# Graph network with two mixtures of experts: the second experts on rows sorted by expert, and every step of a node block in a slot of its own

## Chip, cores and metric

One core of one Trainium2 chip runs the whole network as one program. The metric is the device time of one execution in microseconds (us).

## What is computed

Four stages follow each other, each added to x (2500 nodes, 256 features, fp32) after a layer norm: a relational graph convolution over 40000 edges sorted by target node, six two-of-six experts of three layers, an edge attention with 8 heads and a feed-forward layer of 1024, and eight experts of which each node uses two. The last two are one stage of the program, and the change lies there:

```python
# attention: q[dst] . (k[src] + edge part), softmax over each node's edges, weighted v[src]
x = x + alpha * attn_out
xn = _layernorm(x, ln2_g, ln2_b)
x = x + beta * (gelu(xn @ W1 + b1) @ W2 + b2)
...
# second experts on tokens = layernorm(x), 8 experts, top 2
rw, re = top_k(softmax(tokens @ router_w.T), 2); rw = rw / rw.sum(-1)
combine = zeros((N, 8)).at[arange(N)[:, None], re].set(rw)
out = tokens
for e in range(8):
    h = gelu(tokens @ w1[e] + b1[e]); y = h @ w2[e] + b2[e]
    out = out + combine[:, e:e+1] * y
```

## The kernel before

The nodes are 20 tiles of 128 (NT; 2560 rows, NP), and ten node blocks of two tiles (NC, BC). The edges are 79 groups (NG) of four tiles of 128. Engines run their own instruction streams, and semaphores join them.

**The earlier stages.** The first stage fills tables in DRAM with zeros (L733 to L738). The second, `stage_sums_experts`, gathers rows of a table for every edge tile (POOL, L1058), sums them by node with matmuls (L1346) and runs the first experts. SP (SyncE, which issues the plain loads and stores) serves both.

**`stage_attention` (L1594)** has one list of events, made by `order1` (L1576), that every engine walks through, each doing its part of an event. It is made of 86 slots. Slot i works on edge group i: POOL gathers the keys and values of the group's edges (L1716, four gathers of 128 rows a group, into a ring of nine groups); PE makes the queries (L2063) and the edge features (L2070) of the next group in `slotB`; DVE adds the features to the keys (L1731), multiplies by the queries (L1736), reduces to scores (L1742) and, seven groups later (LAG = 7), weighs the values (L1818); PE sums the weighted values by node in `slotA` (L2086 to L2089). Every fourth slot carries the softmax of four groups.

**Node blocks.** Block b starts at slot 8b + 17, when its nodes' sums are in DRAM, and `SEGMENTS` gives it ten pieces, one a slot between `slotA` and `slotB`: the division (`attention`), the output projection (L2158), the layer norms, the feed-forward layer (`f`, L2171, and `y`, L2180), the router (`logits`, L2202, then `gates` on DVE, L876 to L912), and all eight experts on all tokens: `A` (L2195, four matmuls of 128x256, which the trace counts as eight instructions, as with every fp32 matmul here; then two gelus on ACT, L2046) and `C` (L2222, four more, then `sum_expert` on DVE, L1944, which scales by the gate and adds). So 80 times A and C in all. Steps in one piece that feed each other run one behind the other in the same slot.

**Weights.** `g.mw1` and `g.mw2`, 16 loads of 256 KB (L2267), are resident; SP issues them at the start of the stage. The output is stored per block (L2291). In slots 78 to 85 no new edge group comes, and block 9 and what is left of block 8 run after slot 85.

```python
    start = [(NG // NC + 1) * (b + 1) + LAG + 2 if slots else 8 * b + 1 for b in range(NC)]
```

## Time and profile before

| what | us |
|---|---|
| three runs: median (lowest to highest) | 2085.09 (2082.07 to 2085.62) |
| profiled execution, own time | 2082.03 |
| its span, first to last instruction | 2080.0 |
| PE busy, DVE busy, ACT busy, POOL busy in it | 1745.8, 964.7, 576.7, 661.2 |

The attention stage takes from about 968 us to the end of the span. The profiled execution's own time stands 2.0 us above its span and 3.1 below the median of the three runs. Busy times are shares of the whole span; what a change in one stage is worth has to be read from that stage.

### The profile page before, as it was taken

The numbers are of one execution on the slowest core, as the hardware profiler recorded it, in microseconds if no ns is written. First come the engines' busy times: TensorE is split into PE (matmuls) and PEld (weight loads), VectorE is DVE, ScalarE is ACT, GpSimd is POOL, SyncE is SP. The second block draws the span as 40 slices with busy tenths as digits, with TensorE's granted clock in tenths as the row PEclk, the third lists the DMA queues.
The fourth block names the chain that finished last, engine by engine and source line by source line (L and its number), as shares of the span: only waits on it lengthen the run. The fifth ranks groups of instructions, "written<-read, shape, count | busy, mean of one in ns | idle before, by whom it ended". The sixth has DMA issues, their size and how long they took to land.

```text
span 2080.0 us, 22190 instructions
## 1 busy us (share of the span) xinstructions
PE 1745.8 (84%) x6787; PEld 1053.2 (51%) x6787; DVE 964.7 (46%) x2222; ACT 576.7 (28%) x1334; POOL 661.2 (32%) x650
## 2 busy tenths in 40 slices
PE   3899487999999899973278999999999989999875
PEld 1455122444445445542143666666666666666654
DVE  5432152133243333343276756666657666664221
ACT  2111002223122122310022424333433444342231
POOL 0000475475453540003345433333334334310000
PEclk9999678999999999985556999999999999999897
DMA  6233885474553642115657544544545545421000
GB/s 221 97 132 139 277 221 141 107 191 117 132 155 96 175 114 71 36 56 181 231 143 212 147 132 137 154 137 131 154 124 150 138 134 146 126 74 32 17 6 8
DMA packets 181022, 269.96 MB, mean 130 GB/s; under 512 B 24513, under 2 KB 140181, under 8 KB 178325
## 3 DMA queue, kind: packets, MB, share of 16 engines
q1 hardware_dynamic: 140693, 144.84, 22.5%
q0 software_dynamic: 40192, 123.51, 21.5%
q8 instruction: 60, 0.98, 0.2%
q14 instruction: 77, 0.63, 0.1%
HBM read 196.20 MB, written 72.06 MB: 129 GB/s over the span
## 4 chain that ended last, share of the span: by engine, by line
PE 38%; DVE 6%; ACT 3%; SPq 2%; issue 2%; DMA 2%; DVEq 0%
PE att_psR L2195 8%; PE att_psR L2222 7%; PE att_psG L2089 6%; PE att_psR L2171 4%; PE att_psR L2180 3%; PE att_psE L2070 2%; PE att_psQ L2063 1%; SPq L2267 1%; PE att_psG L2088 1%; DMA att_eft<-in_eft 1%; PE att_psR L2158 1%; DVE att_stat L1853 1%; PE att_psR L2135 1%; PE att_psR L2214 1%; PE att_psG L2086 1%
## 5 line engine op out<-in xcount | busy, mean ns | idle before, releaser
L1716 POOL DMA_INDIRECT att_kv<-table_kv,g_srcI x314 | 336.0, 1070 | 721.9 <-PE att_psG L2089 463.5
L1058 POOL DMA_INDIRECT ex_hg<-table_h,z_idx x314 | 309.8, 987 | 245.0 <-PE ex_psG L1346 164.0
L2195 PE MATMUL att_psR<-att_t,g_mw 128*128 128x256 f32 x640 | 183.7, 438 | 18.6 <-ACT att_t L2041 18.6
L1346 PE MATMUL ex_psG<-ex_hg,ex_oh 128*42 128x256 f32 x628 | 182.1, 414 | 17.8 <-DMA ex_hg<-table_h,z_idx 10.7
L2089 PE MATMUL att_psG<-att_kv,att_oh 128*42 128x264 f32 x628 | 190.4, 431 | 1.2 <-DVE att_kv L1818 0.7
L1731 DVE TENSOR_TENSOR att_kv<-att_kv,att_epb 128x1024 f32<-128x1024 f32 x79 | 96.3, 1219 | 149.1 <-ACT att_epb L1999 146.7
L2195 PEld LDWEIGHTS att_psR<-att_t,g_mw 128*128 128x128 f32 x640 | 135.2, 218 | 49.0 <-issue 28.5
L702 PE MATMUL tab_psH<-e_u,tab_xT 128*128 128x512 f32 x320 | 146.0, 609 | 8.6 <-DVE e_u L506 8.6
L2222 PE MATMUL att_psR<-g_mw,att_h 128*128 128x256 f32 x640 | 149.9, 382 | 0.0
L2222 PEld LDWEIGHTS att_psR<-g_mw,att_h 128*128 128x128 f32 x640 | 122.6, 192 | 20.3 <-issue 3.3
L1944 DVE SCALAR_TENSOR_TENSOR att_acc<-att_psR,att_gate,att_acc 128x256 f32<-128x256 f32 x160 | 69.9, 478 | 134.9 <-PE att_psR L2222 134.9
L1346 PEld LDWEIGHTS ex_psG<-ex_hg,ex_oh 128*42 128x42 f32 x628 | 63.5, 123 | 135.5 <-issue 82.9
L2063 PE MATMUL att_psQ<-att_qw,att_ohT 126*128 126x256 bf16 x316 | 56.1, 307 | 89.1 <-DMA att_eft<-in_eft 72.5
L1373 PE MATMUL ex_psC<-e_experts,ex_h 128*128 128x256 f32 x480 | 120.8, 409 | 8.9 <-DVE ex_acc L1195 8.9
L1266 ACT ACTIVATE ex_h<-ex_psH,g_cols 128x512 f32<-128x512 f32 x120 | 81.6, 686 | 147.1 <-PE ex_psH L1360 147.1
L2046 ACT ACTIVATE att_h<-att_psR,g_cols 128x256 f32<-128x256 f32 x160 | 67.2, 471 | 182.1 <-PE att_psR L2195 172.3
L2089 PEld LDWEIGHTS att_psG<-att_kv,att_oh 128*42 128x42 f32 x628 | 66.5, 126 | 100.2 <-issue 69.6
L1373 PEld LDWEIGHTS ex_psC<-e_experts,ex_h 128*128 128x128 f32 x480 | 97.5, 206 | 32.0 <-issue 17.1
L1195 DVE SCALAR_TENSOR_TENSOR ex_acc<-ex_psC,ex_gate,ex_acc 128x256 f32<-128x256 f32 x120 | 52.0, 477 | 129.1 <-PE ex_psC L1373 129.1
L1360 PE MATMUL ex_psH<-ex_h,e_experts 128*128 128x512 f32 x240 | 110.0, 600 | 0.3 <-ACT ex_h L1266 0.3
L1360 PE MATMUL ex_psH<-ex_xT,e_experts 128*128 128x512 f32 x240 | 109.7, 600 | 0.0
L1279 ACT COPY ex_part<-ex_psG 42x256 f32<-42x256 f32 x79 | 28.9, 365 | 270.5 <-PE ex_psG L1346 262.2
(305 smaller groups left out, 2454.0 us busy)
## 6 DMA issues: line engine op xcount, KB each, us to landing
table_h<-tab_hs SPq DMA_DIRECT2D x20, 1024.0 KB, 3.8
att_eft<-in_eft SPq DMA_DIRECT2D x79, 128.0 KB
ex_db<-table_dst SPq DMA_DIRECT2D x79, 126.0 KB
table_ohT<-ex_ohT SPq DMA_DIRECT2D x79, 126.0 KB
att_ohT<-table_ohT SPq DMA_DIRECT2D x79, 126.0 KB
table_oh<-ex_oh SPq DMA_DIRECT2D x79, 84.0 KB
att_oh<-table_oh SPq DMA_DIRECT2D x79, 84.0 KB
table_x<-e_x SPq DMA_DIRECT2D x10, 512.0 KB, 5.1
```

The source lines that it names most:

```text
L702: ins = nc.tensor.matmul(psH[:, c % 4, :], xT[:, b % 2, k, q * P:(q + 1) * P], Wr[:, k, j * 512:(j + 1) * 512], start=(k == 0), stop=(k == ...
L1058: nc.gpsimd.indirect_dma_start(hg[:, t % RING0, :], None, d.h[:, :], bass.IndirectOffsetOnAxis(ap=g.idx0[:, t:t + 1], axis=0)).then_inc(go ...
L1266: nc.scalar.activation((h1 if what == "A" else h2)[:, e % 2, o, :], psH[:, n % 3, :], ACT.Relu, bias=vec(g, "eb1" if what == "A" else "eb2 ...
L1346: ins = nc.tensor.matmul(psG[0:WG, 0:D], oh[:, i % 3, t % TP, :], hg[:, t % RING0, :], start=(t % TP == 0), stop=last)
L1360: ins = nc.tensor.matmul(psH[:, n % 3, :], w[:, e, k, o * P:(o + 1) * P], x[:, k, :], start=(k == 0), stop=(k == DK - 1))
L1373: ins = nc.tensor.matmul(psC[:, q, :], h2[:, e % 2, k, q * P:(q + 1) * P], g.w3[:, e, k, :], start=(k == 0), stop=(k == DK - 1))
L1716: nc.gpsimd.indirect_dma_start(kv[:, t % (RINGC * TP), H:H + 2 * D], None, d.kv[:, :], bass.IndirectOffsetOnAxis(ap=g.srcI[:, t:t + 1], ax ...
L1731: nc.vector.tensor_tensor(k, k, epb[:, i % 2, :, :].unsqueeze(2).to_broadcast([P, TP, H, DH]), ALU.add).then_inc(s.added, 1)
L2089: ins = nc.tensor.matmul(out[0:WG, :], oh[:, i % 3, t % TP, :], kv[:, t % (RINGC * TP), 0:H * VW], start=(t % TP == 0), stop=end)
L2171: ins = nc.tensor.matmul(out[:, 0:CB], g.f1[:, k, e * P:(e + 1) * P], t1[:, k, :], start=(k == 0), stop=(k == DK - 1))
L2195: ins = nc.tensor.matmul(out[:, c * CB:(c + 1) * CB], g.mw1[:, e, k, c * P:(c + 1) * P], t3[:, k, :], start=(k == 0), stop=(k == DK - 1))
L2222: ins = nc.tensor.matmul(out[:, q * D:(q + 1) * D], h1[:, n % 3, k, q * P:(q + 1) * P], g.mw2[:, e, k, :], start=(k == 0), stop=(k == DK - 1))
```

## The change

The stage keeps its 86 slots, and three things are new.

**1. Slots.** The tables `EARLY`, `LATE1` and `LOADS1` replace `SEGMENTS`: block b starts at slot 8b + 18, and every step of it on each engine has its own slot, 19 in all, so DVE's and ACT's part of a step lies a slot or more behind PE's, and the next matmuls a slot behind that. The eight `f` are two slots of four, and `y` is one step of 16 matmuls (L2446) in one bank, a slot later. In each slot PE makes the edge features of the next group at the start of `slotA` and no longer behind the queries; the input buffers go from two to three.

**2. Sorted rows.** The blocks form three parts of 8, 8 and 4 node tiles (`PARTS1`). Of a part the ranks of its rows by expert are made (`rank`: two matmuls with a triangle and with ones; `ranks`: some 25 small DVE operations in a chain); POOL scatters each node's row twice, to the place of either expert, into a table in DRAM (`scatter`, 2 of 128 rows a tile); and the table is worked through in tiles of 128 rows that each belong to one expert. With n node tiles there are 2n + 7 such tiles, whatever the choices: 23, 23 and 15. A tile is `T` (two transposes), `A1` (four matmuls, 128 columns) and `Y` (two matmuls, 256 columns), each a step apart, with its row load (128 KB), its own expert's weights (two loads of 256 KB, chosen by a register) and its result's store (128 KB). POOL then gathers each node's two results (`G`), and DVE adds them, scaled, to the block's base, which was kept in DRAM and is loaded again (`sum`). The output is stored per node tile. The weights are no longer resident: part 0 has three buffers of its own; parts 1 and 2 have eight that lie in the ring of keys and values, so the first of their loads waits for the last sums.

**3. Zeros.** The tables of sorted rows (61 x 128 KB) are zeroed in the second stage, by SP, ahead of its `load_nodes`.

Part 0's 23 tiles come one a slot in slots 63 to 85. Part 1's ranks are at slot 89, its tiles two a step from 91 on; part 2's ranks follow in 105 and 106. From slot 86 on there are no edges any more, and a "slot" is only a place in the order.

```diff
-INS = 2
+INS = 3
...
+                        sp.wait_ge(s.filled, 1)
+                        for table in d.sorted1:
+                            n = table.shape[0] // P
+                            sp.dma_start(table.rearrange("(t p) c -> p t c", p=P), zero[:, :].unsqueeze(1).to_broadcast([P, n, D])).then_inc(s.zeroed, 16)
...
+PARTS1 = ((0, 1, 2, 3), (4, 5, 6, 7), (8, 9))
+EARLY = {0: (("att", 0),), 4: (("u", 0),), 5: (("xn", 0),), 10: (("yx", 0),), 11: (("n3", 0),), 14: (("gate1", 0),), 15: (("gate2", 0),),
+         17: (("mix", 0),)}
+LATE1 = {1: (("turnA", 0),), 3: (("wo", 0),), 4: (("std", 0),), 6: (("turnN", 0),), 7: tuple(("f", e) for e in range(FK // 2)),
+         8: tuple(("f", e) for e in range(FK // 2, FK)), 9: (("y", 0),), 10: (("std3", 0),), 12: (("turnX", 0),), 13: (("logits", 0),),
+         14: (("exp", 0),), 16: (("gateT", 0), ("bias", 0))}
+LOADS1 = {-1: (("loado", 0),), 3: (("loadu", 0),), 5: (("loadx", 0),), 18: (("keep", 0),)}
...
+RATE1 = 1.0
+WS, WT = 3, 8
...
-    start = [(NG // NC + 1) * (b + 1) + LAG + 2 if slots else 8 * b + 1 for b in range(NC)]
+    period = NG // NC + 1
+    start = [period * (b + 1) + LAG + 3 if slots else period * b + 1 for b in range(NC)]
...
+    for p, blocks in enumerate(PARTS1):
+        first, scatter, work, last, out = part_events(p, range(blocks[0] * BC, (blocks[-1] + 1) * BC), E1)
+        i = start[blocks[-1]] + STEPS1
+        put(late, i - 1, first)
+        put(early, i, [("ranks", p, 0)])
+        end = p == len(PARTS1) - 1
+        while scatter:
+            put(late, i, [scatter.pop(0) for _ in range(len(scatter) if i >= slots else min(2, len(scatter)))])
...
+        put(late, i, [("dispatched", p, 0)])
+        i = max(i + 1, free)
+        owed = 0.0
+        while work:
+            owed += 99.0 if end else RATE1 if i < slots else 2.0
+            while work and owed >= 1.0:
+                put(late, i, work.pop(0))
+                owed -= 1.0
...
+        free = i
+        put(late, i, [("returned", p, 0)])
+        pairs = last[:2]
+        for g_, s_ in zip(last[2:] + [None, None], out):
+            pairs += [s_] + ([g_] if g_ else [])
+        while pairs:
+            put(late, i, [pairs.pop(0) for _ in range(min(len(pairs), 4 if i < slots else 99))])
+            i += 1
...
-                            pool.wait_ge(s.summed, i - RINGC + 1)
+                def gather_group(i):
+                    for t in tiles(i):
                         nc.gpsimd.indirect_dma_start(kv[:, t % (RINGC * TP), H:H + 2 * D], None, d.kv[:, :],
...
+                    for what, b, e in order:
+                        if what == "slotA" and RINGC <= b + 2 < NG:
+                            pool.wait_ge(s.summed, b + 2 - RINGC + 1)
+                            gather_group(b + 2)
+                        if what == "scatter":
+                            for j in range(2):
+                                t = e - token_tiles(b)[0]
+                                nc.gpsimd.indirect_dma_start(d.sorted1[b][:, :], bass.IndirectOffsetOnAxis(ap=pos[:, b, j, t:t + 1], axis=0),
+                                                             n3[:, e // BC % N3, e % BC, :], None).then_inc(scattered[b], 16)
+                        if what == "G":
+                            for j in range(3):
+                                pool.wait_ge(yb_free[j], 16 * len(range(j, tile_no(b, many(b)), 3)))
+                            t, n = e - token_tiles(b)[0], sum_of[b, e]
+                            for j in range(2):
+                                slot = (2 * n + j) % YG
+                                if 2 * n + j >= YG:
+                                    pool.wait_ge(s.out_ready, n - YG // 2 + 1)
+                                nc.gpsimd.indirect_dma_start(yg[:, slot, :], None, d.y1[b][:, :],
+                                                             bass.IndirectOffsetOnAxis(ap=pos[:, b, j, t:t + 1], axis=0)).then_inc(yg_got[slot], 16)
...
+                    if b >= N3:
+                        old = next(n for n, blocks in enumerate(PARTS1) if b - N3 in blocks)
+                        dve.wait_ge(scattered[old], 32 * len(token_tiles(old)))
...
+                    nc.vector.tensor_tensor(K[:, of, :, at:at + BC].rearrange("p e t -> p t e"), r.k[:, 0, :, :], r.k[:, 1, :, :], ALU.add).then_inc(s.K_ready, 1)
...
+                    go(nc.vector.tensor_reduce(count, total.rearrange("p (e t) -> p e t", e=E1), AX.X, ALU.add))
+                    go(nc.vector.tensor_tensor_scan(G8[:, 0:w], none8[:, 0:w], total, 0.0, ALU.add, ALU.add))
+                    go(nc.vector.tensor_tensor(G8[:, 0:w], G8[:, 0:w], total, ALU.subtract))
...
+                    go(nc.vector.tensor_tensor(sel[:, 0, 0:mt, :], end.unsqueeze(1).to_broadcast([P, mt, E1]),
+                                               tio[:, 0:mt].unsqueeze(2).to_broadcast([P, mt, E1]), ALU.is_le))
...
+                                               ten[:, 0:mt].unsqueeze(2).to_broadcast([P, mt, E1]), ALU.is_equal))
...
+                    nc.vector.tensor_copy(yb[:, m_ % 3, :], psR[:, bank["Y", p, n], 0:D]).then_inc(s.y1_ready, 1)
...
+                    dve.wait_ge(acc_got[n % AG], 16 * (n // AG + 1))
+                    for j in range(2):
+                        slot, before_ = (2 * n + j) % YG, (2 * n + j) // YG
+                        dve.wait_ge(yg_got[slot], 16 * (before_ + 1))
+                        if j == 1:
+                            dve.wait_ge(s.half_summed, n + 1)
+                        ins = nc.vector.scalar_tensor_tensor(out=at, in0=yg[:, slot, :], scalar=mm[:, tile, j:j + 1], in1=at, op0=ALU.mult, op1=ALU.add)
+                        ins.then_inc(s.half_summed if j == 0 else s.out_ready, 1)
...
+                    if i + 1 < NG:
+                        features(i + 1)
...
                         queries(i + 1)
-                        features(i + 1)
...
+                            out = take("y", b, 0)
                             for q in range(BC):
-                                ins = nc.tensor.matmul(out[:, q * D:(q + 1) * D], h[:, e % 4, q * P:(q + 1) * P], g.f2[:, e, :], start=False, stop=(e == FK - 1 and q == BC - 1))
+                                for f in range(FK):
+                                    if q == 0:
+                                        pe.wait_ge(s.h_ready, b * FK + f + 1)
+                                    ins = nc.tensor.matmul(out[:, q * D:(q + 1) * D], h[:, f, q * P:(q + 1) * P], g.f2[:, f, :], start=(f == 0), stop=(f == FK - 1))
+                            ins.then_inc(s.y_made, 1)
...
+                            for at, w in ((0, tri), (256, ones)):
+                                ins = nc.tensor.matmul(out[:, at:at + E1 * n].rearrange("p (e t) -> p e t", e=E1), w[:, :], K[:, b, :, 0:n], start=True, stop=True)
+                            ins.then_inc(s.ranked, 1)
...
+                            pe.wait_ge(xd_got[n % 3], 16 * (n // 3 + 1))
+                            for k in range(DK):
+                                ins = nc.tensor.transpose(out[:, k * P:(k + 1) * P], xd[:, n % 3, k * P:(k + 1) * P], g.ident[:, :])
+                            ins.then_inc(s.x_turned, 1)
...
+                            sem_no, times, w = weights_at(b, e)
+                            pe.wait_ge(ws_got[sem_no], 32 * (times + 1))
+                            for o in range(DK):
+                                for k in range(DK):
+                                    ins = nc.tensor.matmul(out[:, o * P:(o + 1) * P], w[:, 0, k, o * P:(o + 1) * P], xdT[:, n % 2, k, :],
+                                                           start=(k == 0), stop=(k == DK - 1))
+                            ins.then_inc(s.a1_made, 1)
...
+                            w = weights_at(b, e)[2]
+                            for k in range(DK):
+                                ins = nc.tensor.matmul(out[:, 0:D], h1[:, n % 2, k, :], w[:, 1, k, :],
+                                                       start=(k == 0), stop=(k == DK - 1))
+                            ins.then_inc(s.y1_made, 1)
...
-                        sp.wait_ge(s.ep_made, i - INS + 1)
+                        sp.wait_ge(s.q_ready, i - INS + 1)
...
+                    sem_no, times, at = weights_at(p, n)
+                    if times:
+                        sp.wait_ge(s.y1_made, tile_no(p, n) + 1 - (WS if p == 0 else WT))
+                    if p == 1 and n == 0 and not redo:
+                        sp.wait_ge(s.summed, NG)
+                    expert = sp.value_load(te[0:1, p, n:n + 1], min_val=0, max_val=E1 - 1)
+                    for j, w in enumerate((d.mw1, d.mw2)):
+                        sp.dma_start(at[:, j, :, :], w[ds(expert, 1), :, :].rearrange("a (k p) o -> p (a k) o", p=P)).then_inc(ws_got[sem_no], 16)
...
-                        for w_sb, w in ((g.mw1, d.mw1), (g.mw2, d.mw2)):
-                            for e in range(E1):
-                                sp.dma_start(w_sb[:, e, :, :], w[e].rearrange("(k p) o -> p k o", p=P)).then_inc(g.weights1, 16)
...
+                        if what == "ranks":
+                            sp.wait_ge(s.te_ready, b + 1)
+                            for n in range(WS if b == 0 else WT):
+                                load_weights(b, n)
+                        if what == "dispatched":
+                            sp.wait_ge(scattered[b], 32 * len(token_tiles(b)))
+                            for n in range(3):
+                                load_sorted(b, n)
+                        if what == "T" and e >= 1 and e + 2 < many(b):
+                            load_sorted(b, e + 2)
+                        if what == "Y":
+                            if e >= 1:
+                                keep_output(b, e - 1)
+                                if e - 1 + (WS if b == 0 else WT) < many(b):
+                                    load_weights(b, e - 1 + (WS if b == 0 else WT))
```

**On PE in a middle slot.** Before, the rows of one slot with sums, experts, output projection, queries and features (`att_psG` are the sums, `att_psR` the block's steps, `att_psQ` and `att_psE` queries and features):

```order
L2089 MATMUL att_psG<-att_kv,att_oh 42x264 x3
L2088 MATMUL att_psG<-att_part,g_follow 1x264
L2089 MATMUL att_psG<-att_kv,att_oh 42x264
L2195 MATMUL att_psR<-att_t,g_mw 128x256 x4
L2222 MATMUL att_psR<-g_mw,att_h 128x256 x12
L2158 MATMUL att_psR<-g_wo,att_t 128x256 x4
L2063 MATMUL att_psQ<-att_qw,att_ohT 128x256 x4
L2070 MATMUL att_psE<-g_we,att_eft 128x32 x4
L2124 MATMUL att_psT<-att_part,g_follow 1x264
```

Now, a slot of part 0's experts (`att_ws` holds the weights of its tiles, `att_xd` the sorted rows):

```order
L2336 MATMUL att_psE<-g_we,att_eft 128x32 x4
L2355 MATMUL att_psG<-att_kv,att_oh 42x264 x3
L2354 MATMUL att_psG<-att_part,g_follow 1x264
L2355 MATMUL att_psG<-att_kv,att_oh 42x264
L2464 MATMUL att_psR<-g_ident,att_gate 8x128 x2
L2470 MATMUL att_psR<-g_mb,att_gateT 128x256 x2
L2438 MATMUL att_psR<-att_t,g_f 128x256 x8
L2485 MATMUL att_psR<-g_ident,att_xd 128x128 x2
L2495 MATMUL att_psR<-att_xdT,att_ws 128x128 x4
L2504 MATMUL att_psR<-att_ws,att_h 128x256 x2
L2328 MATMUL att_psQ<-att_qw,att_ohT 128x256 x4
```

The features stand ahead of the sums, 16 expert matmuls became two transposes and six matmuls of one tile, and the matmuls of `f` stand two for each of four banks with no dependent step behind them.

**On DVE behind the last slot.** Now, from the last node block's normalisation through part 0's sums (L2180) to the router of block 7 (L866 and on), on which part 1's ranks wait:

```order
L2019 RECIPROCAL att_rstd<-att_std 128x2
L2022 TENSOR_SCALAR att_n<-att_u,att_mv,att_rstd 128x256 x2
L2180 SCALAR_TENSOR_TENSOR att_acc<-att_yg,att_mm,att_acc 128x256 x16
L866 COPY att_r_p<-att_psR 128x16
L870 TENSOR_REDUCE att_mm<-att_r_p 128x2
L872 TENSOR_TENSOR att_r_p<-att_r_p,att_mm 128x16
L877 TENSOR_REDUCE att_mm<-att_r_p 128x2
L884 RECIPROCAL att_mm<-att_mm 128x2
L886 TENSOR_TENSOR att_r_p<-att_r_p,att_mm 128x16
L877 TENSOR_REDUCE att_mm<-att_r_p 128x2
```

Part 0's 16 additions, which wait for POOL's gathers, stand ahead of the router that part 1 needs; before, neither gathers nor ranks existed, and a block's sums followed its own router.

**On PE behind the last slot.** Now, from part 1's ranks (L2478) to its first tiles (`att_kv` is the place of the weights now):

```order
L2438 MATMUL att_psR<-att_t,g_f 128x256 x8
L2478 MATMUL att_psR<-att_K,att_tri 128x64
L2478 MATMUL att_psR<-att_K,att_ones 128x64
L2464 MATMUL att_psR<-g_ident,att_gate 8x128 x2
L2470 MATMUL att_psR<-g_mb,att_gateT 128x256 x2
L2438 MATMUL att_psR<-att_t,g_f 128x256 x8
L2446 MATMUL att_psR<-g_f,att_h 128x256 x16
L2402 MATMUL att_psR<-g_ident,att_n 128x128 x4
L2485 MATMUL att_psR<-g_ident,att_xd 128x128 x4
L2495 MATMUL att_psR<-att_xdT,att_kv 128x128 x4
L2425 MATMUL att_psR<-g_wo,att_t 128x256 x4
L2485 MATMUL att_psR<-g_ident,att_xd 128x128 x2
L2495 MATMUL att_psR<-att_xdT,att_kv 128x128 x4
L2504 MATMUL att_psR<-att_kv,att_h 128x256 x2
```

Between part 1's ranks and its first tile stand only steps of block 9; the same engine then alternates tiles with that block's steps.

## Rows read from the trace of the kernel before

**Rows 1.** The page's 40 slices of the span: granted clock and DMA share
```profile
PEclk9999678999999999985556999999999999999897
DMA  6233885474553642115657544544545545421000
```

**Rows 2.** Windows: stretch, length, busy us of each engine, clock, DMA share, GB/s
```profile
967.70:1019.60 51.90, 5.15 (x25) 4.57 (x26) 8.04 (x9) 2.28 (x10) 33.61 (x36) 0.50 1.00 337
1019.60:1055.30 35.70, 20.90 (x88) 16.10 (x88) 24.96 (x31) 8.16 (x31) 0.00 (x0) 0.50 0.17 49
1055.30:1138.40 83.10, 67.86 (x252) 33.23 (x252) 58.63 (x85) 18.56 (x80) 48.62 (x44) 0.66 0.72 206
1138.40:1672.90 534.50, 492.61 (x2341) 348.02 (x2342) 350.33 (x677) 213.69 (x563) 194.56 (x180) 0.94 0.50 140
1672.90:1853.20 180.30, 165.98 (x796) 117.56 (x795) 117.79 (x231) 68.54 (x185) 58.64 (x54) 0.95 0.46 129
1853.20:1935.30 82.10, 74.22 (x310) 49.17 (x308) 35.39 (x90) 29.53 (x66) 0.00 (x0) 0.92 0.08 23
1935.30:2063.00 127.70, 96.86 (x394) 78.71 (x393) 35.52 (x116) 36.20 (x65) 0.00 (x0) 0.88 0.04 11
```

**Rows 3.** Timeline at the stage's start: start us, us, engine, line, operation, count
```profile
984.83 20.63 SPq L2267 DMA_DIRECT2D g_mw<-in_mw  x13
992.24 0.95 POOL L1716 DMA_INDIRECT att_kv<-table_kv,g_srcI  x1 [0.30 <-issue]
...
1019.57 1.03 PE L2063 MATMUL att_psQ<-att_qw,att_ohT 126*128 126x256 bf16 x4 [37.03 <-DMA att_eft<-in_eft]
```

**Rows 4.** Windows in the second stage, where the zeros go now
```profile
245.00:265.00 20.00, 10.85 (x37) 3.53 (x36) 7.72 (x36) 1.10 (x3) 15.12 (x17) 0.74 0.74 208
265.00:285.00 20.00, 15.62 (x58) 5.51 (x56) 11.03 (x56) 1.46 (x4) 15.43 (x16) 0.91 0.92 225
```

**Rows 5.** Timeline of PE in a middle slot
```profile
1407.34 0.60 PE L2063 MATMUL att_psQ<-att_qw,att_ohT 126*128 126x256 bf16 x4
1407.78 0.98 PE L2070 MATMUL att_psE<-g_we,att_eft 65*128 65x32 f32 x8
...
1408.91 1.53 PE L2089 MATMUL att_psG<-att_kv,att_oh 128*42 128x264 f32 x6
...
1411.72 0.36 PE L2106 MATMUL att_psT<-g_ident,att_lnew 1*128 1x1 f32 x2
1412.00 1.99 PE L2195 MATMUL att_psR<-att_t,g_mw 128*128 128x256 f32 x8
1413.83 1.89 PE L2222 MATMUL att_psR<-g_mw,att_h 128*128 128x256 f32 x8
...
1421.33 0.63 PE L2135 MATMUL att_psR<-g_ident,att_n 128*128 128x128 f32 x4 [2.15 <-DVE att_n L1876]
1421.79 0.60 PE L2063 MATMUL att_psQ<-att_qw,att_ohT 126*128 126x256 bf16 x4
```

**Rows 6.** The same timeline, matmuls behind a wait
```profile
1441.42 3.63 PE L2171 MATMUL att_psR<-att_t,g_f 128*128 128x256 f32 x8 [1.20 <-ACT att_t L2031]
```

**Rows 7.** Groups of instructions by line: busy us, mean ns of one
```profile
L1731 DVE TENSOR_TENSOR att_kv<-att_kv,att_epb 128x1024 f32<-128x1024 f32 x79 | 96.3, 1219 | 149.1 <-ACT att_epb L1999 146.7 <-DMA att_kv<-table_kv,g_srcI 2.4
L1944 DVE SCALAR_TENSOR_TENSOR att_acc<-att_psR,att_gate,att_acc 128x256 f32<-128x256 f32 x160 | 69.9, 478 | 134.9 <-PE att_psR L2222 134.9
```

**Rows 8.** DMA issues and landing: KB each, us; first the gathers of L1058
```profile
DMA to landing us min/median/max: 2.7/4.0/8.5
g_mw<-in_mw SPq DMA_DIRECT2D x16, 256.0 KB, 12.5
e_u<-table_agg SPq DMA_DIRECT2D x5, 512.0 KB, 4.1
```

**Rows 9.** Timeline of DVE: first and last of the router's chain, block 9
```profile
1950.64 0.17 DVE L876 COPY att_r_p<-att_psR 128x16 f32<-128x16 f32 x1 [6.84 <-PE att_psR L2202]
...
1956.07 0.17 DVE L912 TENSOR_TENSOR att_gate<-att_r_k 128x16 f32<-128x16 f32 x1
```

More of the change, by code:

```diff
@@ new lines, with sorted_tiles, part_events @@
+LOADS1 = {-1: (("loado", 0),), 3: (("loadu", 0),), 5: (("loadx", 0),), 18: (("keep", 0),)}
+STEPS1 = 16
+PT1 = BC * max(len(p) for p in PARTS1)
+MT1 = 2 * PT1 + E1 - 1
+RATE1 = 1.0
+YG = 4
+AG = 5
+N3 = 5
+WS, WT = 3, 8
+RANKS = 18
+SLOW = ("wo", "y", "logits", "bias", "rank")
+def sorted_tiles(n, experts):
+    return 2 * n + experts - 1
+def part_events(p, tiles, experts):
+    first = [("rank", p, 0)]
+    scatter = [("scatter", p, t) for t in tiles]
+    n = sorted_tiles(len(tiles), experts)
+    work = []
+    for k in range(n + 2):
+        step = []
+        if k < n:
+            step.append(("T", p, k))
+        if 0 <= k - 1 < n:
+            step.append(("A1", p, k - 1))
+        if 0 <= k - 2 < n:
+            step.append(("Y", p, k - 2))
+        work.append(step)
+    last = [("G", p, t) for t in tiles]
+    out = [("sum", p, t) for t in tiles]
+    return first, scatter, work, last, out
@@ L1693, in tiles, with many @@
+        def many(p):
+            return sorted_tiles(len(token_tiles(p)), E1)
+        LASTP = len(PARTS1) - 1
+        assert redo or all(stored_by(b) > DONE_AFTER[b] for b in range(NC))
         def tiles(i):
@@ L2827, in program @@
         g.f2 = m.sb("f2", [P, FK, D])
-        g.mw1, g.mw2 = (m.sb(f"mw{j}", [P, E1, DK, D]) for j in range(2))
         stage_attention(nc, d, g, False)
```

540 lines of the change are left out of this document (358 added, 182 removed), and 9 rows, old and new, of the table SEGMENTS.

## The prediction

> **What bounds the kernel now.** I read the windows first. In the 45 middle slots, the stretch of 534.5 us [rows 2], PE is busy 492.61 us, 10.95 of the 11.88 us of a slot, at a clock of 0.94; DVE is busy 350.33, or 7.79 a slot, and the DMA share is 0.50. So PE sets that stretch. Three other stretches are not PE's: the first 87.6 us of the stage, where DMA is full and then PE at half clock waits (the first two of [rows 2]); slots 8 to 17 (83.1 us), with no block yet, where PE's records fill 67.86 us only because the clock is 0.66; and the tail behind slot 85 (127.7), where steps wait for each other. The page's slices show the same order: half clock around 970 us, 0.9 and more from 1140 on [rows 1].
>
> The timeline of one slot then prices PE's work by the starts of neighbouring instructions [rows 5]: queries 0.44 (1407.34 to 1407.78), sums 2.56 with the attention's features at 0.81, an A 1.83 (1412.00 to 1413.83), four transposes 0.46 (1421.33 to 1421.79). With the softmax's pieces the edge part comes to about 4.28 a slot. A and C together are 3.45, so a block's 8 pairs are 27.6, or 3.45 a slot; the block's other steps (projection, `f`, `y`, transposes, router) are 19.1, or 2.4 a slot. That adds up to 10.1 at full clock, which the 10.95 at 0.94 fits.
>
> **The change, part by part**, against the span of 2080.0.
>
> *Zeros.* 61 tables' tiles of 128 KB are 8.0 MB. At the 337 GB/s that the fullest stretch moved [rows 2] they take 24 us. Their place in the second stage has DMA shares of 0.74, then 0.92 [rows 4], so little of it hides, and the stage's gathers queue behind. I take +20 (8 if the quarter that is free absorbs the most, 30 if SP's own issue delays the loads as well).
>
> *Start of the stage.* 51.9 us at 337 GB/s are 17.5 MB, of which 4.2 MB are the resident weights; their issue holds SP from 984.83 for 20.63 us, and the inputs of the third group land behind them, so PE waits 37.03 us until 1019.57 [rows 3]. Without them 13.3 MB need 39.4 us, to 1007; the slots that now run at 5.1 us each after 1019.6 (seven in 35.7) run beside the gathers, and two of them are left behind: slot 8 starts at 1018 instead of 1055.3. POOL's three new iotas ahead of its gathers cost about 2. Together -35 (-27, if POOL's 36 gathers at 0.95 + 0.30 us [rows 3] set the pace; -40, if nothing is left of it).
>
> *Slots 8 to 17.* The features no longer stand between the queries and the sums' end, so ACT and DVE get them earlier. Of the 8.31 us of a slot DVE works 5.86 [rows 2]; L1731 alone, 1.219 us [rows 7], opens its chain. I close over a third of that gap: 7.4 a slot, -9 (0 to -15).
>
> *The 45 middle slots.* 16 `sum_expert` at 478 ns [rows 7] go from each block, 0.96 a slot, so DVE has 6.9 of work; PE has 4.28 + 2.4 = 6.7. Neither fills a slot, and what a slot takes lies above both. A slot with light steps should take the 7.4 above, 1.0 for DVE's part of the block, and 0.2 for a clock between 0.66 and 0.94: 8.6, five of eight slots. The `f` slots have 4.28 + 3.46 on PE and the `y` slot 4.28 + 6.9; I give them 9.5, 10.5 and 12. Eight slots are 75, a slot 9.3, and 45 of them 418: -116. The ends are 8.0 a slot (-175; DVE's work and one wait) and 10.3 (-71; see the rivals). Part 0's `ranks`, 25 operations in a chain at the 0.21 of the router's chain [rows 9], stop DVE for about 6 once: +6.
>
> *The 15 slots after that* carry one tile each: two transposes 0.23, `A1` half an A's columns 0.92, `Y` the same, together 2.07 on PE, and 768 KB of traffic (weights, rows, result) that the DMA share of 0.46 [rows 2] has room for. PE's 8.7 then exceeds DVE's 6.9; I take 9.8 a slot instead of 12.0, -33 (-15 to -50).
>
> *Slots 78 to 85* have no new groups; 8.75 instead of 10.26, -12 (-20 to +5).
>
> *The tail*, from the end of slot 85. Part 0's last results need 12 us to reach DRAM, and its 16 gathers go at 1.25 each with 4.0 to land [rows 3, 8]: 36 until DVE's last sum. Only then does DVE come to block 7's router, 5.6 us [rows 9], and `ranks`, 5.3 with PE's two matmuls: 47.5 until positions are known. 16 scatters are 20 more, landing and loading 2.7 each: the first tile at 73. A tile costs PE 2.07, and its 768 KB cost 2.33 at 337 GB/s; I take 2.4. So 23 of them are 55, block 8's and 9's steps between them another 20 and the clock 4: 152. Storing (3), 16 gathers and sums (24): 179. `ranks` of part 2, 4, eight scatters 10, landing and loading 5.4: 198. 15 tiles with the pipe's ends are 41, and 4 for the clock: 243. Storing, eight gathers, the last sums and the last store 19, and SP, which issues about five transfers a tile, 6 more: 268 in place of 127.7, +140 (110 if block 9's steps hide in the waits for transfers; 190 if the landings are nearer 8.5 or the 12.5 that weights took under load [rows 8]).
>
> Behind a wait, eight matmuls of the feed-forward step took 3.63 us [rows 6] where the same count takes 1.89 in the stream [rows 5]; yet the tail of before, with many waits, held a mean clock of 0.88 [rows 2], and so I price the tail's tiles at nearly full clock. The Trainium skill, "TensorE: Matmul & The Clock Gate", section "Loop structure matters more than you think", says that a loop which waits for a transfer ahead of each burst of matmuls runs cold; it speaks against this tail, where every tile waits for its rows and weights. By that rule the time would be the slow rival's below.
>
> Sum: +20 - 35 - 9 - 116 + 6 - 33 - 12 + 140 = -39, a span of 2041. With the 2.0 us that the profiled execution's own time (2082.03) has above its span, 2043. The median of the runs shown is 3.1 above that execution.
>
> **The rivals.**
>
> *The loop comes down to DVE's pace.* If the separate slots remove every wait, the clock is granted full and a slot takes the 7.8 us that DVE was busy before: 45 slots 351 (-67 against my term), 15 slots 130 (-17): 1959. For it: no engine has over 6.9 of work. Against it: slots 8 to 17, without any block, already take 8.31.
>
> *Slower: the tail's tiles run at the lower clock.* Its place is every `T`, `A1`, `Y` behind slot 85, 38 tiles; the price is the factor of [rows 6] against [rows 5], so 4.1 a tile instead of 2.4, 1.7 x 38 = +65: 2108. It decides from about 3.4 a tile on, where my gain of 39 is gone. For it: tiles of 2 us of PE's work, paced by transfers of 2.33 and by ACT's copies in two banks in turn. Against it: the 0.88 above.
>
> *Slower: light slots stay at half clock.* With the experts gone PE has 6.7 of work in a slot, and slots 8 to 17, with 4.28, ran at 0.66. If that holds with the blocks, PE takes 10.3 a slot: +45 in the 45 slots and +18 in the 23 behind: 2106.
>
> *The change doesn't do what it says*, for behind slot 85 slots are only an order: DVE's sums stand in it ahead of the router that the next part waits for. If that costs 39 more than I counted, loop and tail cancel: 2082.
>
> **How the numbers follow.** Forecast 0.52, DVE's pace 0.18, cold tail 0.14, half clock in the loop 0.11, cancelled 0.05. 0.2% (4 us) is about what a measurement of this kernel can tell from no change. Faster: 0.52 + 0.18 = 0.70; same 0.05; slower 0.25. The likeliest case's own range is 1985 to 2085, its terms' ends not all falling together. With the rivals' 1959 on one side and 2106 to 2108 on the other the range is 1955 to 2112.
>
> **What would show it.** In the profile after: a gap or longer second stage by about 20 us; slot 8 near 1040 on that clock; 45 slots in some 418 us with DVE nearer to full than PE; about 268 us behind slot 85, with two stretches of 30 us or more in which PE does next to nothing while POOL gathers and scatters. I am wrong if the middle slots stay above 11, if the granted clock in them falls below 0.8, or if tiles behind slot 85 follow each other at over 3.4 us.

## The result

| | median us | lowest to highest | runs |
|---|---|---|---|
| before | 2082.19 | 2069.74 to 2096.52 | 33 |
| changed | 2099.76 | 2078.39 to 2108.89 | 33 |

The changed kernel is a little slower, by 17.6 us: ratio 1.0071, 95% interval 1.0053 to 1.0089, a difference that is clear of the spread of the runs but well below 2%. The forecast was 2043 us and faster. The rows of the changed kernel below are from the execution that stands with the experiments (own time 2094.29, span 2092.6). Executions that lay over 1.5% above the fastest of the same kernel, at a lower granted clock, are left out: one of the changed kernel (2110.64 us) and two of the four in one experiment below.

The start of DVE's addition of the features (L1731 before, L1889 now) marks a slot on either trace. From slot to slot, in us; the forecast's column carries its terms:

| stretch | before | forecast | changed | features last (experiment) |
|---|---|---|---|---|
| start of span to slot 0 | 977.4 | 997.4 | 989.5 | 996.8 |
| slots 0 to 7 | 79.9 | 44.9 | 53.5 | 51.4 |
| slots 8 to 17 | 84.1 | 75.1 | 75.2 | 70.4 |
| 45 slots, 18 to 62 | 536.0 | 426.0 | 450.4 | 377.2 |
| 15 slots, 63 to 77 | 179.9 | 147.0 | 178.3 | 157.7 |
| from slot 78 to the end | 222.7 | 350.7 | 345.7 | 348.1 |

The changed kernel's trace is 51.5 us longer than the forecast's span of 2041. The 45 slots missed by 24.4 and the 15 slots by 31.3; the other stretches nearly cancel (7.9 and 5.0 less, 8.6 and 0.1 more than forecast). Windows of the changed kernel (columns as in [rows 2]):

```profile
1043.00:1118.20 75.20, 58.87 (x254) 29.53 (x254) 56.78 (x83) 15.94 (x75) 46.17 (x42) 0.81 0.71 215
1118.20:1568.60 450.40, 389.52 (x1592) 233.40 (x1592) 313.18 (x588) 152.42 (x454) 209.67 (x193) 0.79 0.58 172
1568.60:1746.90 178.30, 155.57 (x757) 103.81 (x757) 107.83 (x211) 73.24 (x212) 63.24 (x59) 0.89 0.65 195
1746.90:1824.00 77.10, 66.36 (x327) 43.55 (x325) 29.50 (x78) 40.21 (x89) 0.94 (x1) 0.95 0.36 114
1824.00:2092.60 268.60, 133.53 (x722) 104.70 (x722) 62.29 (x214) 72.25 (x180) 61.26 (x63) 0.76 0.53 168
```

In the 45 slots PE's records fill 389.5 of 450.4 us, but at a clock of 0.79, where [rows 2] had 0.94. The waits of PE in these slots, changed kernel first, then the kernel before (who waited for whom, us in total, times, longest):

```profile
PE att_psE L2336 <- ACT att_epb L2246: 53.7, 36, 2.7
PE att_psR L2470 <- ACT att_gateT L2318: 5.1, 4, 3.4
```

```profile
PE att_psR L2195 <- ACT att_t L2041: 12.8, 6, 2.2
PE att_psR L2135 <- DVE att_n L1876: 10.9, 5, 2.3
PE att_psR L2171 <- ACT att_t L2031: 7.2, 6, 1.2
```

The separate slots did what they say: the waits of one block step for another (L2195, L2135, L2171), 31 us before, are gone but for 5. In their place stands one wait that was not there, 53.7 us at L2336, the edge features, for ACT's copy of the features. Before, that instruction (L2070) had no idle time ahead of it in the whole span; now it has 120 us, 79.6 of them for the copy. The other 40.3 are the wait for the first inputs, which before stood ahead of the queries (37.03 in [rows 3]). Groups by line, the kernel before and then the changed one:

```profile
L2070 PE MATMUL att_psE<-g_we,att_eft 65*128 65x32 f32 x632 | 90.8, 292 | 0.0
```

```profile
L2336 PE MATMUL att_psE<-g_we,att_eft 65*128 65x32 f32 x632 | 106.8, 321 | 119.9 <-ACT att_epb L2246 79.6 <-DMA att_eft<-in_eft 40.3
```

How it arises is seen on PE and ACT in two neighbouring slots (timeline; only these two engines):

```profile
1349.34 3.72 PE L2438 MATMUL att_psR<-att_t,g_f 128*128 128x256 f32 x16
...
1352.23 0.47 ACT L2285 ACTIVATE att_h<-att_psR,g_cols 128x256 f32<-128x256 f32 x1 [0.39 <-PE att_psR L2438]
...
1352.89 0.60 PE L2328 MATMUL att_psQ<-att_qw,att_ohT 126*128 126x256 bf16 x4
1353.10 0.47 ACT L2285 ACTIVATE att_h<-att_psR,g_cols 128x256 f32<-128x256 f32 x1 [0.39 <-PE att_psR L2438]
...
1353.47 0.86 ACT L2252 ACTIVATE att_S<-att_S,g_ews 128x8 f32<-128x8 f32 x4
...
1354.23 0.25 ACT L2246 COPY att_epb<-att_psE 128x128 f32<-128x128 f32 x1
...
1354.62 1.05 PE L2336 MATMUL att_psE<-g_we,att_eft 65*128 65x32 f32 x8 [0.59 <-ACT att_epb L2246]
...
1358.16 7.17 PE L2446 MATMUL att_psR<-g_f,att_h 128*128 128x256 f32 x32
...
1365.17 0.60 PE L2402 MATMUL att_psR<-g_ident,att_n 128*128 128x128 f32 x4
...
1365.61 0.60 PE L2328 MATMUL att_psQ<-att_qw,att_ohT 126*128 126x256 bf16 x4
1365.81 0.58 ACT L2272 COPY att_t<-att_psR 128x512 f32<-128x512 f32 x1 [7.17 <-PE att_psR L2402]
...
1366.29 0.87 ACT L2252 ACTIVATE att_S<-att_S,g_ews 128x8 f32<-128x8 f32 x4
```

PE is through with `f` and the queries at 1353.5. ACT still has the last gelu (1353.10), then scales the scores (L2252, 1353.47), and only then copies the features (L2246, 1354.23). The features of the next group overwrite what that copy reads, so PE starts them at 1354.62, behind a wait of 0.59, and the sums, which need none of this, stand behind the features. In the next slot the same happens behind the copy of PE's transposes (1365.81). A step "one slot behind" is so on DVE; on ACT the block's copy stands in the same slot as PE's matmuls, ahead of the copy that the next slot now opens with.

Two slots on, where PE has little block work, the wait is longer and the clock is low (0.64 granted from 1370 to 1382). Timeline of PE:

```profile
1373.30 0.27 PE L2382 MATMUL att_psT<-g_ident,att_M 128*1 128x128 f32 x1
1375.88 1.89 PE L2336 MATMUL att_psE<-g_we,att_eft 65*128 65x32 f32 x8 [2.31 <-ACT att_epb L2246]
1377.70 2.86 PE L2355 MATMUL att_psG<-att_kv,att_oh 128*42 128x264 f32 x6
```

Eight feature matmuls take 1.89 us behind a wait of 2.31, where those at 1354.62 took 1.05, and the sums behind them 2.86 where [rows 5] had 1.53: nearly twice as long, as at 1.2 GHz and not at 2.4.

### The profile page after: what moved, and what is told of

Its sections match the earlier page's. It is cut to its first block, busy times and chain, and to the rows that moved or that the text cites. A ratio compares the mean times of both kernels' runs of the same rounds, so it can differ in the third digit from the quotient of the medians.

```text
span 2109.0 us, 22538 instructions
## 1 busy us (share of the span) xinstructions
PE 1661.5 (79%) x6357; PEld 948.3 (45%) x6357; DVE 939.5 (45%) x2200; ACT 564.8 (27%) x1392; POOL 740.9 (35%) x733
## 4 chain that ended last, share of the span: by engine, by line
PE 32%; ACT 6%; issue 4%; DMA 4%; SPq 3%; POOL 2%; DVE 1%; ACTq 0%; POOLq 0%; DVEq 0%
PE att_psG L2355 9%; PE att_psE L2336 4%; PE att_psR L2438 4%; PE att_psR L2446 3%; PE att_psR L2495 2%; ACT att_S L2252 2%; PE att_psR L2504 2%; PE att_psG L2354 2%; PE att_psR L2425 1%; DMA table_o<-att_part 1%; ACT L2257 1%; POOL att_yg L1873 1%; DMA att_yg<-table_y,att_pos 1%; DMA att_eft<-in_eft 1%; SPq L2540 1%
## 5 line engine op out<-in xcount | busy, mean ns | idle before, releaser
L2355 PE MATMUL att_psG<-att_kv,att_oh 128*42 128x264 f32 x628 | 223.6, 490 | 0.0
L2336 PE MATMUL att_psE<-g_we,att_eft 65*128 65x32 f32 x632 | 109.6, 326 | 119.7 <-ACT att_epb L2246 77.7
L1350 PE MATMUL ex_psG<-ex_hg,ex_oh 128*42 128x256 f32 x628 | 177.2, 405 | 16.4 <-DMA ex_hg<-table_h,z_idx 8.9
L2336 PEld LDWEIGHTS att_psE<-g_we,att_eft 65*128 65x128 f32 x632 | 103.7, 249 | 144.5 <-issue 126.4
L1889 DVE TENSOR_TENSOR att_kv<-att_kv,att_epb 128x1024 f32<-128x1024 f32 x79 | 96.1, 1216 | 70.7 <-ACT att_epb L2246 45.9
L1873 POOL DMA_INDIRECT att_yg<-table_y,att_pos x40 | 38.1, 952 | 249.5 <-DMA table_y<-att_yb 233.4
L2355 PEld LDWEIGHTS att_psG<-att_kv,att_oh 128*42 128x42 f32 x628 | 73.5, 139 | 105.8 <-issue 81.3
L2240 ACT COPY att_part<-att_psG 42x264 f32<-42x264 f32 x79 | 29.4, 372 | 318.1 <-PE att_psG L2355 316.5
L2438 PE MATMUL att_psR<-att_t,g_f 128*128 128x256 f32 x320 | 92.6, 453 | 26.5 <-ACT att_t L2278 26.2
L702 PEld LDWEIGHTS tab_psH<-e_u,tab_xT 128*128 128x128 f32 x320 | 61.5, 195 | 80.1 <-issue 70.5
L1976 DVE TENSOR_TENSOR att_kv<-att_kv,att_p 128x1024 f32<-128x1024 f32 x79 | 96.0, 1215 | 1.7 <-ACT att_p L2229 1.7
```

Source lines behind the costliest of these rows:

```text
L702: ins = nc.tensor.matmul(psH[:, c % 4, :], xT[:, b % 2, k, q * P:(q + 1) * P], Wr[:, k, j * 512:(j + 1) * 512], start=(k == 0), stop=(k == ...
L1350: ins = nc.tensor.matmul(psG[0:WG, 0:D], oh[:, i % 3, t % TP, :], hg[:, t % RING0, :], start=(t % TP == 0), stop=last)
L1889: nc.vector.tensor_tensor(k, k, epb[:, i % 2, :, :].unsqueeze(2).to_broadcast([P, TP, H, DH]), ALU.add).then_inc(s.added, 1)
L1976: nc.vector.tensor_tensor(kv[:, b:b + TP, 0:H * VW].rearrange("p t (a c) -> p t a c", c=VW)[:, :, :, 0:DH], kv[:, b:b + TP, H + D:H + 2 * ...
L2336: ins = nc.tensor.matmul(psE[:, t * DH:(t + 1) * DH], eft[:, i % INS, t * P:(t + 1) * P], g.we[:, :], start=True, stop=True)
L2355: ins = nc.tensor.matmul(out[0:WG, :], oh[:, i % 3, t % TP, :], kv[:, t % (RINGC * TP), 0:H * VW], start=(t % TP == 0), stop=end)
```

## The experiments

### The changed kernel again

> The changed kernel once more, for a profile beside the others of the same chip. Both theories: about 2100 us, 45 middle slots near 450 us, tail near 268 us.

2094.29 us; 45 slots 450.4, tail 268.6 behind slot 85. These are the rows above. The two theories, A and B, are stated with the next experiment.

### Features at the end of a slot

```diff
 def slot_first(i):
-    if i + 1 < NG:
-        features(i + 1)
...
 def slot_second(i):
...
         queries(i + 1)
+        features(i + 1)
...
-    sp.wait_ge(s.q_ready, i - INS + 1)
+    sp.wait_ge(s.ep_made, i - INS + 1)
```

> The changed kernel with the edge features behind the queries again, at the end of a slot. Theory A (the place of the features makes PE wait at each slot's start for ACT's copy of the features, which stands behind ACT's block step and its scaling: 53 us in the 45 middle slots, 14.5 us in the 15 after, and the clock drops behind it): those waits go, the 45 slots take 390 to 410 us instead of 453, the 15 slots about 160 instead of 178, the whole about 2035 us. Theory B (what a slot takes is set by DVE's and ACT's own chain, and PE only waits where it has time): the wait shows up at the sums or the queries instead, and the whole stays at 2090 to 2105 us.

2005.30 us, ratio to before 0.9666 (0.9596 to 0.9737). 94 us less than the changed kernel's median, and 89 less than its one run beside it, for one call moved by half a slot; that is more than theory A asked for. The wait at L2336 is gone, and the clock is back (windows, then waits of PE in the 45 slots):

```profile
1118.60:1495.80 377.20, 333.55 (x1597) 203.85 (x1595) 311.15 (x588) 154.04 (x454) 208.90 (x192) 0.89 0.69 204
1495.80:1653.50 157.70, 139.36 (x752) 97.09 (x751) 106.42 (x211) 74.90 (x212) 69.21 (x60) 0.95 0.75 222
```

```profile
PE att_psQ L2328 <- DVE att_kv L1894: 13.4, 16, 2.3
PE att_psG L2355 <- issue: 9.5, 15, 0.9
PE att_psT L2371 <- DVE att_fnew L1930: 9.3, 4, 3.2
PE att_psR L2469 <- ACT att_gateT L2318: 6.9, 4, 5.3
```

The 45 slots lost 73.2 us. PE's idle time in them fell from 60.9 (450.4 less 389.5 busy) to 43.6 (377.2 less 333.6): the 53.7 went, and smaller waits for DVE came in its place. The other 55.9 are busy time, for the same instructions (x1592 and x1597), so the greater part of the gain goes with the clock, 0.89 for 0.79. In slots 8 to 17 it was otherwise: there the clock was lower with the features last (0.70 for 0.81), and the slots were still 4.8 us shorter.

### The same move in the kernel before

```diff
-INS = 2
+INS = 3
...
 def features(i):
+    pe.wait_ge(in_got[i % INS], 48 * (i // INS + 1))
...
 def slot_first(i):
+    if i + 1 < NG:
+        features(i + 1)
...
 def slot_second(i):
...
         queries(i + 1)
-        features(i + 1)
...
-    sp.wait_ge(s.ep_made, i - INS + 1)
+    sp.wait_ge(s.q_ready, i - INS + 1)
```

> The kernel before with only the features moved to the start of a slot and three input buffers. Theory A: PE waits for ACT's copy at each slot's start, about 1 us in most of 60 slots: 30 to 60 us slower than before, 2110 to 2140 us. Theory B: within 10 us of before.

2221.69 and 2238.93 us against 2081.78 beside it: some 149 us slower, two and a half times theory A's upper end of 60 (median of all four: 2250.15). In a loop that PE bounded at 11.9 us a slot, the 45 slots went from 536 to 656, with the same wait on top (58.7 us) and the clock down to 0.82:

```profile
PE att_psE L2071 <- ACT att_epb L1999: 58.7, 35, 3.4
PE att_psR L2137 <- DVE att_n L1876: 10.9, 5, 2.3
```

```profile
1128.90:1784.70 655.80, 572.01 (x2343) 378.82 (x2344) 355.85 (x699) 215.41 (x569) 179.89 (x180) 0.82 0.39 114
1784.70:2012.70 228.00, 204.54 (x804) 135.80 (x804) 117.96 (x218) 66.42 (x183) 53.21 (x54) 0.79 0.35 100
```

So the move costs by itself, without the rest of the change; the third buffer that came with it gives 13 us in slots 8 to 17 and nothing behind them (last experiment). The move cost twice its wait because the same instructions of PE took longer: 572 us busy for the 493 of [rows 2], at 0.82 for 0.94.

### Two ways to take the wait away and keep the features early

On PE, between the sums and the block's step:

```diff
 def slot_first(i):
-    if i + 1 < NG:
-        features(i + 1)
...
         sums(j)
+    if i + 1 < NG:
+        features(i + 1)
```

> The changed kernel with the features between the sums and the block's step of a slot, so that ACT has some 2.5 us more before PE waits for its copy. Theory A (PE waits for the copy only because it stands at the slot's start): the wait of 54 us in the 45 slots falls under 10 us, and the whole comes to 2000 to 2020 us. Theory B (earlier features are bad for another reason, as DVE's or ACT's order): the whole stays above 2060 us.

2015.76 us (0.9679, 0.9630 to 0.9729); the wait at L2336 is gone from the 45 slots, which take 389.6 us. On ACT alone, with PE's order as in the change:

```diff
 if what == "slotA":
     slot_first(b)
+    if b + 1 < NG:
+        features(b + 1)
 if what == "slotB":
     if b < NG:
         scale(b)
-    if b + 1 < NG:
-        features(b + 1)
```

> The changed kernel with PE's features still at the start of a slot, but ACT's copy of them ahead of the block's step and of the scaling in ACT's order. Theory A (what PE waits for is ACT's place in its queue): the wait of 54 us goes, and the whole comes to 1990 to 2020 us with PE's order unchanged. Theory B (the place on PE itself costs): above 2060 us.

2004.06 us (0.9631, 0.9579 to 0.9682), the same as with the features last; the 45 slots take 381.1 us, at a clock of 0.88. Theory A held from all sides: the features may stand first on PE if ACT's copy doesn't stand last. Theory B fell. Early features give nothing by themselves either: 2004.06 and 2005.30 are one time.

### The sums of a part among the next part's tiles

```diff
 order1:
+    for p in range(len(PARTS1) - 1):
+        moved = [e for e in out if e[0] in ("G", "sum") and e[1] == p]
+        out = [e for e in out if e not in moved]
+        chunks = [moved[0:3]] + [moved[j:j + 2] for j in range(3, len(moved), 2)]
+        for k, chunk in enumerate(chunks):
+            at = out.index(("Y", p + 1, 1 + k)) + 1
+            out[at:at] = chunk
```

> The changed kernel with the gathers and sums of a part put between the tiles of the next part instead of ahead of the router that the next part's ranks need. Theory A (the tail is one chain of gathers, sums, router, ranks, scatters): part 0's 24 us and part 1's 24 us leave the chain, the tail takes about 225 us instead of 268, the whole about 2057 us. Rival (the tail's tiles are paced by transfers, and the gathers among them slow them as much): 2085 to 2100 us.

2072.70 us (0.9968, 0.9933 to 1.0003 against before), 21.6 less than the changed kernel's 2094.29 beside it (27 less than its median): theory A's 43 only by half, or little more. In the changed kernel PE stood still four times behind slot 85 (timeline of PE, those instructions alone):

```profile
1848.93 6.03 PE L2438 MATMUL att_psR<-att_t,g_f 128*128 128x256 f32 x16 [27.32 <-ACT att_t L2278]
...
1882.78 1.14 PE L2485 MATMUL att_psR<-g_ident,att_xd 128*128 128x128 f32 x4 [13.20 <-DMA att_xd<-table_sorted]
...
1994.65 2.07 PE L2470 MATMUL att_psR<-g_mb,att_gateT 8*128 8x256 f32 x4 [21.86 <-DVE att_A L2132]
2016.14 1.09 PE L2485 MATMUL att_psR<-g_ident,att_xd 128*128 128x128 f32 x4 [19.41 <-DMA att_xd<-table_sorted]
```

The first, 27.32 us, is the chain of the prediction: sums wait for gathers, the router of block 7 for the sums, ACT's exponential for the router, and behind that in ACT's queue the copy that `f` needs. With the sums late it is 1.20 us (first row; the second is the next long wait):

```profile
1820.52 6.70 PE L2445 MATMUL att_psR<-att_t,g_f 128*128 128x256 f32 x16 [1.20 <-ACT att_t L2285]
...
1855.51 0.66 PE L2492 MATMUL att_psR<-g_ident,att_xd 128*128 128x128 f32 x2 [13.28 <-DMA att_xd<-table_sorted]
```

From slot 78 to part 1's first tile it took 111.4 us instead of 136.0, and from there to part 2's first tile 123.7 instead of 133.3; but from part 2's first tile to the end 88.9 instead of 76.5. So the first wait left the chain for good (24.6); of the 24 that part 1's sums were to give, only 9.6 came off ahead of part 2's tiles, and among these 12.4 went back. The trace shows where. Part 1's results are copied out of their banks by ACT, but part 2's by DVE, and in DVE's order part 1's sums, which wait for gathers, now stand between these copies. From 1979 to 2032, part 2's tiles (waits of DVE, then of PE):

```profile
DVE att_acc L2187 <- DMA att_yg<-table_y,att_pos: 15.4, 11, 2.5
PE att_psR L2502 <- DVE att_yb L2176: 10.1, 11, 2.4
```

In the changed kernel PE waited 1.6 us for these copies (L2495, att_yb L2169). It is the features' mistake on another engine; a version with ACT copying part 2's results was not run.

Both edits together:

> Features at the end of a slot and the sums of a part among the next part's tiles, both edits in one. If the two lie in different stages and add: 2005 minus 27 is 1978 us, the 45 slots at 377 and what is behind slot 78's start at about 325. If the late sums only paid because the loop was slow: 1995 to 2005 us.

1982.65 us (0.9509, 0.9460 to 0.9558). The two gains lie in different stretches and add.

### The zeros in the loop

In three stores, ahead of the first scatter:

```diff
-for table in d.sorted1: sp.dma_start(table..., zero...)     # second stage
...
 if what == "scatter":
+    pool.wait_ge(zeroed, 16 * len(d.sorted1))
...
 if what == "slotA":
     load_group(b + INS, features)
+    if b in (20, 28, 36):
+        sp.dma_start(table.rearrange("(t p) c -> p t c", p=P), yb[:, 0, :].unsqueeze(1).to_broadcast([P, n, D]))
```

> The two edits of the combined kernel, and the zeroing of the tables moved from the second stage into slots 20, 28 and 36 of the loop, behind the inputs on SP's queue, with POOL waiting for it ahead of its first scatter. If the zeros hold up the second stage (it ends 12 to 16 us later than before): 12 to 16 us less than the combined kernel and no longer loop. If they only used DMA time that was free there: within 4 us of it. If the 3 MB pieces hold up the loop's inputs: the 45 slots take 10 us more.

1984.98 us, as the combined kernel. The stage's first load came 24 us earlier, and the 45 slots took 404.3 instead of the combined kernel's 383.7, the 15 slots 166.8 instead of 160.0. Then in 61 stores, two a slot:

```diff
+    for _ in range(2):
+        if b >= 10 and pieces:
+            sp.dma_start(pieces.pop(0), yb[:, 0, :])     # 128 KB
```

> The combined kernel (features last, sums late) with the zeroing moved into the loop as 61 pieces of 128 KB, two a slot in slots 10 to 40, where moving it in three large pieces gave the stage's start 24 us and took 27 back in the loop. If the large pieces cost because the loop's inputs queue behind 3 MB at once: the 45 slots stay within 6 us of 384 and the whole comes to 1962 us. If 8 MB of traffic cost the same wherever they lie: 1980 to 1985 us.

1960.03 us (0.9437, 0.9372 to 0.9501): the best version, 23 us less, with the 45 slots at 379.0. The same 8 MB lie in the same loop; the pieces are smaller, and spread over 31 slots. What differs is what waits behind them. Waits for DMA of DVE with three stores:

```profile
DVE att_u L2045 <- DMA att_u<-table_u: 17.6, 2, 10.7
```

and of PE, with three stores and with 61:

```profile
PE att_psG L2359 <- DMA att_oh<-table_oh: 10.0, 2, 5.0
```

```profile
PE att_psG L2359 <- DMA att_oh<-table_oh: 1.6, 2, 0.9
```

With three stores, SP's small loads (`att_oh`, `att_u`) kept PE or DVE waiting for up to 10.7 us; with pieces of 128 KB for at most 0.9, and `att_u` not at all. For POOL's gathers, which SP does not issue, the three stores changed nothing: DVE waited 12.8 us for them with three stores, 12.4 with none in the loop, 16.4 with the pieces (slots 8 to 77). So what was held up is SP's own loads, and not all transfers alike. The Trainium skill, "DMA: Bandwidth & Descriptors", section "Queues, rings and completion order", says that SP and ACT each own one row of rings, and that descriptors are consumed in ring order. By that a load that SP issues behind a large store has all of the store ahead of it, and these waits agree. The section "Rules for kernel authors" there advises at least 1 MiB per DMA for bandwidth; here, where bandwidth was not short (DMA share 0.69 in the 45 slots with the features last), pieces of 128 KB were worth 25 us over stores of 2 to 3 MB. Whether the size or the spacing of the pieces did it is open: small pieces one behind the other were not run.

### What separate slots are worth

The kernel before with the second experts left out (no `A`, no `C`, output of tokens, bias and x alone), its other steps packed as before:

```diff
-    (("turnX", 0), ("A", 0), ("logits", 0), ("A", 1)),
-    (("mix", 0), ("A", 2), ("C", 0), ("A", 3)),
...
+    (("turnX", 0), ("logits", 0)),
+    (("mix", 0),),
+    (),
+    (),
+    (("out", 0),))
```

> The kernel before with the second experts left out (its output is tokens, bias and x alone): the blocks' steps stand packed, as before, with the features last. It prices what separate slots are worth, beside the 377 us that the 45 slots take with separate steps and features last, where no expert tile runs yet either. If separate slots pay by the 34 us of waits that stood in those slots before: the 45 slots take 400 to 420 us. If they don't: 370 to 388 us. What the experts alone took of the 536 us is the rest.

1869.62 us in one run; the 45 slots take 439.3, and PE's waits are of the kind that separate slots remove (first 400 us of them; then the window of the 45 slots):

```profile
PE att_psR L2134 <- DVE att_n L1876: 24.4, 5, 5.1
PE att_psR L2202 <- ACT att_t L2040: 10.7, 5, 2.2
```

```profile
1137.50:1576.80 439.30, 384.07 (x1691) 234.10 (x1691) 319.33 (x619) 146.71 (x458) 195.51 (x180) 0.81 0.59 169
```

Then with three input buffers:

```diff
-INS = 2
+INS = 3
...
         load_group(1, features)
+        load_group(2, features)
```

> The kernel before without the second experts once more, now with three input buffers in place of two and nothing else. It tells which part of the gap between packed and separate steps (439 us against 377 in the 45 slots, 86 against 70 in slots 8 to 17) is the third buffer. If PE's waits for the inputs' transfers were slots 8 to 17's only loss: 70 to 76 us there, and 430 to 440 in the 45 slots, so that the separate slots are worth 50 to 60 us. If the third buffer is what counts in both: 45 slots near 390.

1857.46 us in one run: slots 8 to 17 take 72.4 instead of 85.9, the 45 slots 443.2. So the third buffer is worth 13 us ahead of the first block and nothing behind it. The 45 slots of the changed design thus read: 536 before; 97 less without the experts; 62 to 66 less by the new slots (439 and 443 against 377, which also holds part 0's `ranks`); 73 more by the features' place. Each of these differences also holds a difference of clock. Of the 62, 50.5 are busy time of PE (384.1 for 333.6), at a clock of 0.81 for 0.89 and in 1691 instructions for 1597; only 11.6 are idle time. What separate slots are worth with the same clock and the same instructions was not run.

## Why the prediction was wrong

**The step that failed** is the one on slots 8 to 17, on which the loop's terms were built: "The features no longer stand between the queries and the sums' end, so ACT and DVE get them earlier." It costed a moved instruction by who gets its result earlier and left out what it waits for. At the end of a slot its wait for ACT's copy had long been met; at the start of the next it is the newest thing on ACT's queue, behind that slot's gelus, copies and scaling, and everything PE does in the slot stands behind it. Against the kernel with the features last it cost 4.8 us in slots 8 to 17, 73 in the 45 slots and 21 in the 15; in the medians, 2099.76 against 2005.30, 94. Without it the change is faster, by 3.3%. The forecast for slots 8 to 17, 75.1, met 75.2 by luck and for a wrong reason: the third buffer gave 13 there, and the features took some back.

**The loop without that.** With the features last a slot takes 8.4 us, nearer to the rival of DVE's pace (7.8) than to the forecast's 9.3. Part of this stood in its base already, the slot without a block: 7.0 with the features last for the 7.4 taken; the rest is not split up by any run. So the features cost 98.6 us in the three stretches together and the trace missed by 51.5: errors of opposite sign partly hid each other. (Two sums of the prediction are off: 75 us for eight slots are 9.4 a slot and not 9.3, which is 3 us in the 45; and 36, 5.6 and 5.3 make 46.9 and not 47.5.) The rival of light slots at half clock gave 10.3 and 2106 us, and the changed kernel has 10.0, a clock of 0.79 and 2099.76; it got place, size and sign right, but as cause it named PE's lighter load, and with that load unchanged the clock was 0.89 when the wait was gone. So in these 45 slots the clock went with the wait. It does not do so everywhere: in slots 8 to 17 it was 0.70 without the wait and 0.81 with it, and the packed kernel without the experts, its features last, had 0.81 in its 45 slots.

**The 15 slots with a tile each**: 178.3 for 147. 20.6 of it are the features again. The other 10.7 come from the tile's term, which was mis-sized: I let the tile cost 0.5 us on top of a slot's 9.3, but with the features last a slot went from 8.4 to 10.5, by all of the tile's 2.07. That is some 24 us in 15 slots, of which the quicker slot took back about 14.

**What held.** Zeros: slot 0 came 12 us later in this trace, and 20 on average (993.7 in six profiles with the zeros in the second stage, 973.4 in four of the kernel before and its variants) for the 20 forecast. The start gave 26 (79.9 to 53.5) of the 35. The tail: 123 us more from slot 78 on, for 128; the 268 behind slot 85 were met as a sum, since its legs were not. The first tile of part 1 came 59 us behind slot 85 for the 73 forecast, that of part 2 133 later for 125, and the end 76 after that for 70. Its tiles follow each other in 2.5 us for the 2.4 taken (transposes of successive tiles, timeline of PE):

```profile
2022.35 0.44 PE L2485 MATMUL att_psR<-g_ident,att_xd 128*128 128x128 f32 x2
...
2024.89 0.44 PE L2485 MATMUL att_psR<-g_ident,att_xd 128*128 128x128 f32 x2
...
2027.43 0.44 PE L2485 MATMUL att_psR<-g_ident,att_xd 128*128 128x128 f32 x2
```

So the cold tail did not come: the mean of 0.76 behind slot 85 (the last window above) comes from the stretches in which PE stands still and from what follows them, and these tiles run at full clock (1.00 granted from 2022 to 2052), with waits of at most 0.7 us between them. The rule of the Trainium skill, "TensorE: Matmul & The Clock Gate", section "Loop structure matters more than you think", has PE go cold where a long wait for a transfer stands ahead of every matmul. It did not decide here, as the tiles' waits were short; the half-speed rows at 1375.88 are behind a wait for another engine.

## What to carry to other kernels

Before an instruction is moved ahead in an in-order stream, list what it waits for at its new place and what stands ahead of that on the other engine's queue; a wait that was free at the end of a step can set the pace at the start of the next. Spreading steps over slots, with what came along, paid here (some 62 us of 439), and it needs all engines to keep the distance: here ACT's copies stood in PE's own slot. Large stores that nobody waits for are better issued in pieces, between the loads that somebody does wait for, as the 25 us here show.

## What the runs showed of the hardware

A wait's price was larger than its length: 54 us of it cost 73 in the 45 slots of the changed kernel, and 59 us cost 120 in those of the kernel before, as the granted clock was lower with it, 0.79 for 0.89 and 0.82 for 0.94, for everything else that PE did there. And 8 MB of zeros cost 20 to 27 us in three large stores, in either of two stages, and nothing that could be seen in 61 small ones spread over 31 slots (45 slots 379.0 us, for 383.7 with no zeros among them).
